# Cross-attention and MoE block: LayerNorm folded into a centred Wq and the exponential's scale, with the first loads in another order

## The diff under test

The rows of Wq are centred (their sum over the input dimension, divided by 128, is taken off each), so raw x through the combined matrix gives what x less its mean gave. x is therefore transposed as loaded, and the factor `rstd` of each query row becomes the scale of the exponential; the chunk maxima are taken negated, scaled by `rstd`, and their minimum is the bias. The first batch's context comes in four pieces of one PSUM bank, each split and scored by itself, one of the four subtractions on POOL. x of the first two batches and Wq are issued from ACT's queue, Wk and the context from SP's. x of the last two batches is issued later. Statistics of the second batch, the router's constants, and two of the three casts of the second context move to later places.

```diff
--- before
+++ after
...
+        def bank_cols(k):
+            return slice(k * SEG, (k + 1) * SEG if k < BANKS - 1 else KEYS)
...
-            load_x(0)
-            for c, (a, e) in enumerate(CHUNKS):
-                sp.dma_start(cT[:, 0, a:e], ctxT[0][:, a:e]).then_inc(l_cT_first[c], 16)
-                if c == 0:
-                    load_x(1)
+            sp.dma_start(wk_sb[:, :], wk).then_inc(l_wk, 16)
+            for k in range(BANKS):
+                m = bank_cols(k)
+                sp.dma_start(cT[:, 0, m], ctxT[0][:, m]).then_inc(l_cT_first[k], 16)
             sp.dma_start(cT[:, 1, :], ctxT[1]).then_inc(l_cT[1], 16)
-            load_x(2)
             for b in range(BATCHES):
+                if b == 2:
+                    sp.wait_ge(s_cThi0, BANKS)
+                    sp.wait_ge(s_cTlo0, BANKS - 1)
+                    sp.wait_ge(s_cTlo0p, 1)
+                if b == 3:
+                    sp.wait_ge(s_cThi, NCH)
+                    sp.wait_ge(s_cTlo, NCH)
                 if b >= 2:
-                    sp.wait_ge(s_cThi, NCH * (b - 1))
-                    if b == 2:
-                        sp.wait_ge(s_cTlo0, NCH)
-                    else:
-                        sp.wait_ge(s_cTlo, NCH * (b - 2))
                     sp.dma_start(cT[:, b % 2, :], ctxT[b]).then_inc(l_cT[b], 16)
                 sp.dma_start(cN[:, b, 0:FULL_KT * D], ctxN[b]).then_inc(l_cN[b], 16)
                 sp.dma_start(cN[0:TAIL, b, FULL_KT * D:KT * D], ctxTail[b]).then_inc(l_cN[b], 16)
...
-            rsqrt(vareps, rstd, group_tiles[1], s_var, 2, s_rstd)
+            m2 = bank_cols(2)
+            pool.wait_ge(s_cThi0, 3)
+            nc.gpsimd.tensor_tensor(cT_lo[:, 0, m2], cT[:, 0, m2], cT_hi[:, 0, m2].bitcast(F32),
+                                    ALU.subtract).then_inc(s_cTlo0p, 1)
...
+            rsqrt(vareps, rstd, group_tiles[1], s_var, 2, s_rstd)
             rsqrt(vareps, rstd, group_tiles[2], s_var, 3, s_rstd)
...
         def _(act):
+            act.dma_start(x_sb[:, 0:QT, :], x[:, 0:QT * D]).then_inc(l_x[0], 16)
             act.dma_start(wq_sb[:, :], wq).then_inc(l_wq, 16)
-            act.dma_start(wk_sb[:, :], wk).then_inc(l_wq, 16)
+            act.dma_start(x_sb[:, QT:2 * QT, :], x[:, QT * D:2 * QT * D]).then_inc(l_x[1], 16)
...
+            def cT_high0(k):
+                m = bank_cols(k)
+                act.wait_ge(l_cT_first[k], 16)
+                nc.scalar.copy(cT_hi[:, 0, m], cT[:, 0, m]).then_inc(s_cThi0, 1)
             def cT_high(b, c):
                 a, e = CHUNKS[c]
-                act.wait_ge(l_cT_first[c] if b == 0 else l_cT[b], 16)
+                act.wait_ge(l_cT[b], 16)
                 if b >= 2:
                     act.wait_ge(s_score, NCH * QT * (b - 1))
                 nc.scalar.copy(cT_hi[:, b % 2, a:e], cT[:, b % 2, a:e]).then_inc(s_cThi, 1)
...
                 s = QT * b + qt
                 a, e = CHUNKS[c]
                 act.wait_ge(s_max, s + 1)
+                act.wait_ge(s_rstd, group_of(s) + 1)
                 if b >= 2:
                     act.wait_ge(s_turn, PAIRS * (b - 1))
                 banks = CHUNK_BANKS[c][1] - CHUNK_BANKS[c][0] + 1
                 nc.scalar.activation(probs[:, b % 2, qt, a:e].rearrange("p (k w) -> p k w", k=banks),
-                                     chunk_scores(s, c), ACT.Exp, bias=neg_max[:, s:s + 1],
+                                     chunk_scores(s, c), ACT.Exp, bias=exp_bias[:, s:s + 1], scale=rstd[:, s:s + 1],
                                      accum_out=chunk_sum[:, s, c:c + 1]).then_inc(s_exp, 1)
...
-            cT_high(0, 0)
+            move_x(0)
+            cT_high0(0)
             act.wait_ge(s_wqk, 1)
             nc.scalar.copy(wqk[:, :], ps_m[:, 0:D]).then_inc(s_wqk_sb, 1)
-            move_x(0)
+            cT_high0(1)
             q_high(0)
-            cT_high(0, 1)
-            cT_high(0, 2)
+            cT_high0(2)
             move_x(1)
+            cT_high0(3)
             q_high(1)
-            for c in range(NCH):
-                cT_high(1, c)
+            cT_high(1, 0)
...
                         exponential(b, qt, c)
                         if 1 + c < len(after):
                             move_pair(after[1 + c])
-                    if qt == 0 and 1 <= b < BATCHES - 1:
-                        for c in range(NCH):
+                    if qt == 0 and b < BATCHES - 1:
+                        for c in range(1 if b == 0 else 0, NCH):
...
-            def norm_x(k):
-                dve.wait_ge(s_rstd, k + 1)
-                for t in group_tiles[k]:
-                    ins = nc.vector.tensor_scalar(xn[:, t, :], x_sb[:, t, :], meanvar[:, t, 0:1], rstd[:, t:t + 1],
-                                                  ALU.subtract, ALU.mult)
-                    ins.then_inc(s_xn, 1)
+            def center_wq():
+                dve.wait_ge(l_wq, 16)
+                nc.vector.tensor_reduce(wq_negsum[:, :], wq_sb[:, :], AX.X, ALU.add,
+                                        negate=True).then_inc(s_wqsum, 1)
+                dve.wait_ge(s_wqsum, 1)
+                nc.vector.scalar_tensor_tensor(out=wq_cent[:, :], in0=wq_negsum[:, 0:1].broadcast_to([P, D]),
+                                               scalar=1.0 / D, in1=wq_sb[:, :],
+                                               op0=ALU.mult, op1=ALU.add).then_inc(s_wqcent, 1)
             def q_low(k):
...
-            def cT_low0(c):
-                a, e = CHUNKS[c]
-                dve.wait_ge(s_cThi, c + 1)
-                nc.vector.tensor_tensor(cT_lo[:, 0, a:e], cT[:, 0, a:e], cT_hi[:, 0, a:e].bitcast(F32),
+            def cT_low0(k):
+                m = bank_cols(k)
+                dve.wait_ge(s_cThi0, k + 1)
+                nc.vector.tensor_tensor(cT_lo[:, 0, m], cT[:, 0, m], cT_hi[:, 0, m].bitcast(F32),
                                         ALU.subtract).then_inc(s_cTlo0, 1)
...
+                                        ALU.max, negate=True).then_inc(s_cmax, 1)
             def maximum(b, qt):
                 s = QT * b + qt
                 dve.wait_ge(s_cmax, NCH * (s + 1))
-                nc.vector.tensor_reduce(neg_max[:, s:s + 1], chunk_max[:, s, :], AX.X, ALU.max,
-                                        negate=True).then_inc(s_max, 1)
+                dve.wait_ge(s_rstd, group_of(s) + 1)
+                nc.vector.tensor_scalar(scaled_max[:, s, :], chunk_max[:, s, :], rstd[:, s:s + 1], None,
+                                        ALU.mult, ALU.min, accum_out=exp_bias[:, s:s + 1]).then_inc(s_max, 1)
...
             nc.vector.memset(cT_lo[:, :, KEYS:KEYS_EVEN].bitcast(F32), 0.0).then_inc(s_tailz, 1)
-            router_constants()
+            center_wq()
             x_stats(0)
-            norm_x(0)
-            x_stats(1)
             cT_low0(0)
-            norm_x(1)
             q_low(0)
             cT_low0(1)
-            cT_low0(2)
+            cT_low0(3)
...
                 for qt in range(QT):
                     before, after = pairs_of(b, qt)
                     chunk_maximum(b, qt, 0)
+                    chunk_maximum(b, qt, 1)
                     if b == 0 and qt == 0:
                         q_low(1)
-                    chunk_maximum(b, qt, 1)
+                    if b == 0 and qt == 1:
+                        x_stats(1)
...
                         yT_low(b - 2)
                     if b == 1 and qt == 0:
-                        norm_x(2)
+                        router_constants()
                     if qt == 1 and b >= 1:
                         w_high(b - 1)
                     if b == 2 and qt == 0:
...
             def turn_x(k):
+                pe.wait_ge(l_x[k], 16)
                 if k == 1:
                     pe.wait_ge(s_wqk_sb, 1)
                 if k == 2:
                     pe.wait_ge(s_exp, NCH * QT)
                 for n, t in enumerate(group_tiles[k]):
-                    pe.wait_ge(s_xn, t + 1)
-                    ins = nc.tensor.transpose(turned_at[k][:, n * P:(n + 1) * P], xn[:, t, :], ident[:, :])
+                    ins = nc.tensor.transpose(turned_at[k][:, n * P:(n + 1) * P], x_sb[:, t, :], ident[:, :])
                 ins.then_inc(s_xT, 1)
...
             def query(k):
                 pe.wait_ge(s_xT_sb, k + 1)
+                if k == 0:
+                    pe.wait_ge(s_wqk_sb, 1)
                 cols = group_cols(k)
-                nc.tensor.matmul(query_at[k][:, 0:cols.stop - cols.start], wqk[:, :], xnT[:, cols],
+                nc.tensor.matmul(query_at[k][:, 0:cols.stop - cols.start], wqk[:, :], xT_sb[:, cols],
                                  start=True, stop=True).then_inc(s_q, 1)
...
                 if c == 0 and qt == 0 and b < NGROUP:
                     pe.wait_ge(s_qhi, b + 1)
                     pe.wait_ge(s_qlo, b + 1)
-                pe.wait_ge(s_cThi, NCH * b + c + 1)
-                if b == 0:
-                    pe.wait_ge(s_cTlo0, c + 1)
-                else:
+                if b >= 1:
```

(65 more changed lines are left out.)

## The program it belongs to

```python
# x (4, 256, 128), ctx_1024 (4, 1601, 128), float32; Wq, Wk, Wv (128, 128)
def layernorm(x):                      # no gain, no bias
    return (x - mean(x)) / sqrt(var(x) + 1e-5)

def xattn(query, key):
    Q, K, V = query @ Wq.T, key @ Wk.T, key @ Wv.T
    return softmax(Q @ K.T) @ V        # per batch, 256 queries, 1601 keys

x = x + tanh(g_xattn[0]) * xattn(layernorm(x), ctx_1024)
x = x + tanh(g_ffn[0]) * moe(layernorm(x))   # 16 experts, grouped top 4, and a shared one
```

## Baseline

| | |
|---|---|
| timed launches, us | 123.65, 124.77, 125.2 (median 124.77) |
| span of the profiled execution, us | 123.1 |
| busy: PE, PE weight loads | 112.3 us (91%), 94.7 us (77%) |
| busy: DVE, ACT, POOL | 92.9 us (75%), 65.7 us (53%), 50.2 us (41%) |
| chain that ended last | PE 37%, DVE 33%, DMA 11%, issue 7%, ACT 7%, POOL 2% |

### One profiled run, no edit

The page is one execution under the profiler, slowest core; times in us unless marked ns, Lnnn a source line. Parts: engine busy times, 40 slices in busy tenths (PEclk is TensorE's granted clock), DMA queues, the critical chain, the costliest instruction groups (busy, mean ns, idle before and its releaser), DMA issues.

```text
span 123.1 us, 1927 instructions
## 1 busy us (share of the span) xinstructions
PE 112.3 (91%) x584; PEld 94.7 (77%) x584; DVE 92.9 (75%) x259; ACT 65.7 (53%) x144; POOL 50.2 (41%) x45
## 2 busy tenths in 40 slices
PE   5989989979969999999999998969998969999990
PEld 5879968949959889798988887848875748888860
DVE  2678878808998639896799994898999958766442
ACT  4255997476359182747583335328954265644500
POOL 2241903199934806230250230182453547566400
PEclk9999999999999999999999999999999999999999
DMA  3997699950033000000000000000000000020002
GB/s 105 334 367 235 258 413 426 409 204 7 0 66 134 0 0 0 0 0 0 5 0 0 0 3 0 0 0 0 5 0 0 0 0 3 0 88 3 5 0 85
DMA packets 4067, 9.71 MB, mean 79 GB/s; under 512 B 852, under 2 KB 2520, under 8 KB 4056
## 3 DMA queue, kind: packets, MB, share of 16 engines
q1 hardware_dynamic: 3768, 9.45, 20.7%
q10 hardware_dynamic: 288, 0.13, 0.4%
HBM read 9.06 MB, written 0.52 MB: 78 GB/s over the span
## 4 chain that ended last, share of the span: by engine, by line
PE 37%; DVE 33%; DMA 11%; issue 7%; ACT 7%; POOL 2%; DVEq 1%; ACTq 0%
DMA cT<-in_ctxT 9%; PE ps_x L962 6%; PE ps_s L892 5%; PE ps_s L894 5%; PE ps_s L893 5%; DVE attn_scale L663 4%; DVE chunk_max L637 3%; PE ps_x L946 3%; DVE y L683 3%; DVE stats L599 2%; PE ps_x L1041 2%; DMA x_sb<-in_x 2%; PE ps_x L1062 2%; POOL rstd L366 2%; PE ps_x L1064 2%
## 5 line engine op out<-in xcount | busy, mean ns | idle before, releaser
L962 PE MATMUL ps_x<-pT,cN 128*128 128x256 f32 (+1 forms) x104 | 26.9, 381 | 0.2
L416 POOL TENSOR_TENSOR z_lo<-probs,z_hi 128x512 fp32r<-128x512 f32 x11 | 14.2, 1293 | 13.9 <-ACT z_hi L515 13.9
L962 PEld LDWEIGHTS ps_x<-pT,cN 128*128 128x128 f32 (+1 forms) x104 | 17.7, 190 | 2.0 <-issue 0.7
L452 ACT ACTIVATE probs<-ps_s,neg_max 128x800 f32<-128x800 f32 (+2 forms) x21 | 14.6, 705 | 4.1 <-DVE neg_max L643 3.9
L946 PE MATMUL ps_x<-ident,probs 128*128 128x128 f32 (+1 forms) x104 | 16.0, 274 | 0.5 <-ACT probs L452 0.5
L637 DVE TENSOR_REDUCE chunk_max<-ps_s 128x1 f32<-128x800 f32 (+2 forms) x21 | 14.3, 708 | 2.6 <-PE ps_s L894 2.4
L790 DVE TENSOR_TENSOR probs<-probs,ps_s 128x512 f32<-128x512 f32 (+1 forms) x17 | 11.0, 654 | 6.6 <-PE ps_s L894 4.7
L366 POOL TENSOR_TENSOR rstd<-vareps,neghalf 128x2 f32<-128x2 f32 (+1 forms) x7 | 6.3, 900 | 23.3 <-DVE vareps L605 23.3
L464 ACT COPY pT<-ps_x 128x512 f32<-128x512 f32 x16 | 9.4, 586 | 11.2 <-PE ps_x L946 11.1
L509 ACT ACTIVATE probs<-ps_s 128x512 f32<-128x512 f32 (+1 forms) x19 | 10.9, 579 | 8.3 <-PE ps_s L894 8.1
L892 PE MATMUL ps_s<-yT_hi,w_hi 128*128 128x512 f32 x36 | 14.8, 412 | 0.5 <-DVE probs L790 0.5
(11 more groups left out here) (128 smaller groups left out, 228.3 us busy)
## 6 DMA issues: line engine op xcount, KB each, us to landing
cN<-in_ctxN SPq DMA_DIRECT2D x4, 768.0 KB
cT<-in_ctxT SPq DMA_DIRECT2D x3, 800.5 KB, 11.0
w_raw<-in_w1T SPq DMA_DIRECT2D x1, 576.0 KB, 11.1
w_raw<-in_w3T SPq DMA_DIRECT2D x1, 576.0 KB, 12.0
w_raw<-in_w2T SPq DMA_DIRECT2D x1, 576.0 KB, 3.6
out_T<-xnT SPq DMA_DIRECT2D x4, 128.0 KB, 1.8
cT<-in_ctxT SPq DMA_DIRECT2D x1, 400.0 KB, 3.9
x_sb<-in_x SPq DMA_DIRECT2D x2, 128.0 KB, 3.0
```

What stands on the lines that cost most here:

```text
L416: nc.gpsimd.tensor_tensor(z_lo[:, k, :], z[i % Z_RING], z_hi[:, k, :].bitcast(F32), ALU.subtract).then_inc(s_zlo, 1)
L452: nc.scalar.activation(probs[:, b % 2, qt, a:e].rearrange("p (k w) -> p k w", k=banks), chunk_scores(s, c), ACT.Exp, bias=neg_max[:, s:s + 1],
L962: ins = nc.tensor.matmul(ps_o[:, 0:SEQ], cN[0:r, b, t * D:(t + 1) * D], pT[0:r, g % PT_RING, n * SEQ:(n + 1) * SEQ], start=(t == 0), stop= ...
```

## A guess before measuring

The third batch's context, landing at 23 us behind other loads in its queue, was to bound the kernel and hide most of a 1 to 2 us earlier start. The sum: 0 to 1 us off 124.77, so 124.1 us, range 122.2 to 125.4.

## On the chip

The edit cost 1.2% of the run time.

The changed kernel takes 125.71 us (median of 125.42 to 126.05), the kernel before beside it 124.98 us (123.65 to 125.31). The ratio is 1.0115, with a 95% interval of 1.0074 to 1.0155: slower, by about one per cent, and outside the predicted range. The span of the profiled execution went from 123.1 to 123.9 us.

The account below looks back on a forecast made before the run.

Parts of the forecast that it names:

- The step that failed: Behind 25 us: the change adds little; the exponential has one more operand, the router's constants replace the normalisation that is gone.
- of the same size: Behind 25 us: the changed maximum was taken to be an operation as large as the one before.
- The step that held: ACT's 2.44 us wait for the third context: with landing at 23 us, it grows 1 to 2 us, hiding the earlier start.
- The strongest way to a slower time: Smaller first pieces and later casts delay the second batch, context lands later: 126 us; slower by over 2% had chance 0.05.
- The size of the early gain: First ten microseconds: first score starts at 7 to 8 us instead of 8.99 us, so 1 to 2 us early.

## Review

### Why the prediction was wrong

**The main cause.** The kernel became about one per cent slower (125.71 us against 124.98 us) because the exponential's scale was turned from a constant into a column with one value for each row. That makes each of the 24 exponentials about 0.09 us longer (930 to 1021 ns at 800 columns, 588 to 680 ns at 400). In three of the eight tiles that length is passed on to the end. With nothing but such a column, filled with ones, the kernel before took 1.0102 times its time (interval 1.0061 to 1.0142); the whole change took 1.0115 times (1.0074 to 1.0155); and the change with a constant scale only 1.0041 times (1.0010 to 1.0072).

On this duration the Trainium skill, "ScalarE: Activation LUTs", section "What ACT_TABLE_LOAD costs", says that each 128x1 operand read through a pointer adds about 93 ns to an activation. The traces agree: 91 to 92 ns at 800 and at 400 columns.

**The step that failed** is the sentence that behind 25 us the change adds little, since the exponential "has one more operand". The operand was seen and put into the sum as nothing. No row before showed its price, and the operation was not counted per tile: three exponentials stand in a row in each of eight tiles. Nor was it asked what stands behind them. On ACT, the casts of the fourth batch's context follow the exponentials of one tile; POOL's split of that context waits for them, POOL's reciprocal root stands behind the first part of the split, and DVE needs that root for rows that it normalises ahead of its next maximum. Behind the exponentials of the next tile stand the copies of yT (the normalised rows, transposed, that go to the experts). DVE's and then POOL's work on the expert weights follows these, and DVE's next maximum came only when POOL had finished (POOL's split ended at 49.97 us before and 50.58 us after, the maximum began at 50.65 and 51.25 us). Each time the next exponentials wait for the maximum. So 0.28 us comes in at each of two tiles: the exponentials that start level at 35.65 us are followed by some 0.34 us late and then by some 0.67 us late. The stretch between the second tile of the third batch and that of the fourth grew by 0.68 us, of the 0.8 us by which the span grew. With the scale alone put into the kernel before, the stretch grew by 0.55 us; with the scale left out of the change, by 0.14 us. Behind the last tile's exponentials 0.27 us comes in once more: the copy of yT is 0.90 us late there, little more than the span at the end.

**The small remainder.** That 0.14 us would fit the maximum, which the prediction called an operation "of the same size": it is now 217 and 83 ns where 156 ns stood. On the path, from its start to the exponential's, it takes 0.26 us instead of 0.19 us (43.51 to 43.77 us, 43.24 to 43.43 us), twice in that stretch. No run changed the maximum alone, so this is not shown. The kernel before with only the casts late has the old maximum, and its stretch is 0.09 us longer too, so one trace of each does not settle it. The 0.4% (0.5 us) left without the scale is more than this stretch holds, and the rest of it was not located.

**The step that held**, in part by luck, is that the start does not reach the end. The prediction had ACT's wait for the third batch's context, landing near 23 us, swallow an early start. What it swallowed was a delay: a product of the third tile's scores came 2.78 us later, and ACT's former wait of 2.44 us went into that. The context landed at 23.07 us before and at 22.6 us after, and ACT began its casts at 23.09 us and at 22.96 us. So ACT, and no longer the landing, came last in the changed kernel, and a longer delay would have moved these casts. POOL's split of the expert weights, which follows these casts, then ended at 34.80 and 34.72 us, and the next tiles started level.

The change also puts two of the three casts of the second batch's context behind the first tile's exponentials. With these late casts alone the kernel before was not slower (ratio 0.9963, interval 0.9932 to 0.9994), though a product waited 1.26 us for them; with the casts put back ahead, the changed kernel still took 1.0087 times the time of before (1.0054 to 1.0119). The strongest way to a slower time that was named, 126 us, had the casts behind the first exponentials delay the second batch and the context land later. The delay was there, the later landing was not, and the delay cost nothing at the end that these times can tell. That 125.71 us lies close to those 126 us is chance.

**The size of the early gain** was wrong too. The first score was to start 1 to 2 us sooner and started 0.54 us sooner. The product of the two weights, expected at about 5 us, started at 5.46 us and before the change at 5.33 us. PE was still at its warming products when the transposes of x, which no longer needed the normalisation, started at 5.03 us, and the product came behind these. The query's product, which waits for it, started at 6.86 us, against 7.20 us before. The first exponential even came 1.07 us later. Both kernels stand level near 36 us all the same, so this error does not show at the end.

**What stays open** is the 0.4% by which moving the casts alone made the kernel before faster. Its third context was issued 1.4 us sooner, because issuing one load of expert weights took 0.44 us and not 2.81 us; but with only the scale added that took 0.44 us too, and the casts of that context did not start sooner (23.16 us). The runs do not say why the issue differs, nor whether the 0.4% comes from it.

### What to carry to other kernels

Before folding a factor into another instruction "for free", price the new operand: a per-row column in place of a constant cost 0.09 us each time here. It was paid in 24 exponentials, and passed on to the end in three of the eight tiles, to take the normalisation out of a start whose gain was hidden. Count how often the changed instruction stands in a repeated chain, and what waits behind it on its engine; an engine busy 53% of the time can still pass every 0.1 us on. And when two traces are laid side by side, find the point where they stand level again (here near 36 us): in this case what was lost before it was hidden, and what was lost behind it was the result.

### What the runs showed of the hardware

An exponential's scale from a column added the same 91 to 92 ns at 400 and at 800 columns, so it is a fixed cost here and not one per element. The DVE operation that reduces into an accumulator shows up as two instructions (217 and 83 ns), the second a read of the accumulator. A DVE scaling of 128x2 values took 0.23 us while POOL was idle, and 1.05 to 2.58 us while POOL split the expert weights, each time ending 0.02 to 0.03 us after that split; the traces do not show what holds it.
